# A decoder layer with routed experts: the gate's product in column groups, and the residual of the first round added outside TensorE

## The diff under test

Three things change. The gate's weights are no longer split: its tile is plain f32, 32 columns for each of the four feature tiles (8 used, the rest zero), and each feature tile's product goes to its own group of 32 rows of the PSUM bank, with x's parts read as f32. The four groups are added by the `fold` product, which now contracts 128 rows instead of 16. The gate's products follow the first up product instead of standing between its parts. Last, `add_x` goes: GpSimd adds x's two parts into `stage` ahead of time, VectorE adds `acc` to it, ScalarE makes the hi part from `stage` and VectorE the lo part. The load of the norm's residual into `stage` now waits until that is over.

```diff
-        w_gate = sb("w_gate", [P, KT * C * 16 + 112], F32R)
-        row_space = sb("row_space", [64, S])
-        gate_t = row_space[0:16, :]
-        w_rows = row_space[32:64, :]
-        fold = sb("fold", [16, 8])
+        w_gate = sb("w_gate", [P, KT * C * GW])          # GW = P // KT = 32
+        gate_t = sb("gate_t", [P, S])
+        w_rows = sb("w_rows", [32, S])[:]
+        fold = sb("fold", [P, 8])
...
-        ORDER = [("gate", 0), ("h0", 0), ("h1", 0), ...
+        ORDER = [("h0", 0), ("gate", 0), ("h1", 0), ...
...
 load_res(i), for each t
-                    if i:
-                        apart(sp, s_out[t], 16 * i, s_passed["sp"])
+                    apart(sp, s_xt, KT * i + t + 1, s_passed["sp"])
...
 GpSimd, ahead of the variances of sequence i
+                if t == 0:
+                    for m in range(KT):
+                        if i:
+                            pool.wait_ge(s_xload[m], 16 * 2 * i)
+                            pool.wait_ge(s_out[m], 16 * i)
+                        else:
+                            pool.wait_ge(s_lo, len(pieces) - FIRST)
+                        pool.tensor_tensor(stage[:, m, :], xt[0][:, m, :].bitcast(F32), xt[1][:, m, :].bitcast(F32),
+                                           ALU.add).then_inc(s_xsum, 1)
...
 ScalarE
-                act.wait_ge(s_slot, filled(c, ("gate", 0)))
-                act.activation(gate_t, bank(c, ("gate", 0))[0:16, :], ACT.Copy).then_inc(s_gatecopy, 1)
 ... after the first unit's h0:
+                        if u == 0 and m == 0:
+                            act.wait_ge(s_slot, filled(c, ("gate", 0)))
+                            act.activation(gate_t[:], bank(c, ("gate", 0))[:], ACT.Copy).then_inc(s_gatecopy, 1)
...
-                        act.wait_ge(s_acc, c * KT + m + 1)
-                        act.activation(xt[0][:, m, :], acc[m][:], ACT.Copy).then_inc(s_xhi, 1)
+                        act.wait_ge(s_sum, i * KT + m + 1)
+                        act.activation(xt[0][:, m, :], stage[:, m, :], ACT.Copy).then_inc(s_xhi, 1)
...
 TensorE, gate_and_up
-                    at = (j * KT + k) * 16
-                    for b in range(2):
-                        mm = pe.matmul(bank(c, ("gate", 0))[:], w_gate[:, at:at + P], xt[b][:, k, :],
-                                       start=(k == 0 and b == 0), stop=(k == KT - 1 and b == 1))
-                    if k == KT - 1:
-                        mm.then_inc(s_slot, 1)
...
                     up_k(c, 0, 0, k)
+                for b in range(2):
+                    for k in range(KT):
+                        at = (j * KT + k) * GW
+                        mm = pe.matmul(bank(c, ("gate", 0))[GW * k:GW * (k + 1), :], w_gate[:, at:at + GW],
+                                       xt[b][:, k, :].bitcast(F32), start=(b == 0), stop=(b == 1),
+                                       skip_group_check=True)
+                mm.then_inc(s_slot, 1)
...
-            def add_x():
-                for m in range(KT):
-                    for part in range(2):
-                        pe.matmul(acc[m][:], ident[:], xt[part][:, m, :], start=False, stop=False)
...
                 if j == 0:
-                    add_x()
                     last_dn(c)
...
 VectorE, end of a first round
-                    for m in range(KT):
-                        dve.wait_ge(s_xhi, i * KT + m + 1)
-                        dve.tensor_tensor(xt[1][:, m, :], acc[m][:], xt[0][:, m, :].bitcast(F32),
-                                          ALU.subtract).then_inc(s_xt, 1)
+                    for m in range(KT + 1):
+                        if m < KT:
+                            dve.wait_ge(s_xsum, i * KT + m + 1)
+                            dve.wait_ge(s_acc, c * KT + m + 1)
+                            dve.tensor_tensor(stage[:, m, :], stage[:, m, :], acc[m][:], ALU.add).then_inc(s_sum, 1)
+                        if m:
+                            dve.wait_ge(s_xhi, i * KT + m)
+                            dve.tensor_tensor(xt[1][:, m - 1, :], stage[:, m - 1, :], xt[0][:, m - 1, :].bitcast(F32),
+                                              ALU.subtract).then_inc(s_xt, 1)
```

More of the change, by code:

```diff
@@ L944, in feed_forward @@
     WB = 3
+    GW = P // KT
     LASTU = UNITS - 1
@@ L990, in feed_forward @@
         ring = [ctx.enter_context(nc.psum_tensor(f"ring{m}", [P, S], F32)) for m in range(4)]
-        ORDER = [("gate", 0), ("h0", 0), ("h1", 0), ("h0", 1), ("z0", 0), ("z1", 0), ("h1", 1), ("z0", 1), ("z1", 1)]
+        ORDER = [("h0", 0), ("gate", 0), ("h1", 0), ("h0", 1), ("z0", 0), ("z1", 0), ("h1", 1), ("z0", 1), ("z1", 1)]
         for u in range(2, UNITS):
@@ L1033, in feed_forward @@
         s_gsplit = sem("s_gsplit")
+        s_xsum = sem("s_xsum")
+        s_sum = sem("s_sum")
         s_xhi = sem("s_xhi")
@@ L1184, in _ @@
             for t, value in ((half[:], -0.5), (zero[:], 0.0), (scratch, 0.0), (fold[:], 0.0),
-                             (least[:], 2.0 ** -126), (pick[:], 0.0), (gate_t, 0.0)):
+                             (least[:], 2.0 ** -126), (pick[:], 0.0)):
                 step(pool.memset(t, value))
@@ L1189, in _ @@
             pool.memset(half[:], -0.5).then_inc(s_prep, 1)
-            mark(fold[:], ALU.not_equal, 0, [[-1, NE]], 1)
-            mark(fold[:], ALU.not_equal, -NE, [[-1, NE]], 1)
+            for k in range(KT):
+                mark(fold[:], ALU.not_equal, -GW * k, [[-1, NE]], 1)
             step(pool.affine_select(out=least[:], in_=least[:], compare_op=ALU.is_ge, fill=0.0, base=0,
@@ L1202, in _ @@
             for n in range(B * TT):
-                t = n % TT
+                i, t = divmod(n, TT)
+                if t == 0:
[7 more added lines that the diff above has]
+                                           ALU.add).then_inc(s_xsum, 1)
                 apart(pool, s_var, n + 1, s_passed["pool"])
@@ L1442, in link @@
                 dve.wait_ge(s_link, count[0])
-            link(dve.memset(w_gate[:].bitcast(mybir.dt.uint32), 0))
+            link(dve.memset(w_gate[:], 0.0))
             dve.wait_ge(s_const, 16 * 4)
-            wg = w_gate[:, 0:C * KT * 16].rearrange("p (a n) -> p a n", n=16)
+            wg = w_gate[:].rearrange("p (a n) -> p a n", n=GW)
             raw = h[:, 0, 0:C * KT * NE].rearrange("p (a n) -> p a n", n=NE)
-            link(dve.tensor_copy(wg[:, :, 0:NE], raw))
-            dve.tensor_tensor(wg[:, :, NE:16], raw, wg[:, :, 0:NE].bitcast(F32), ALU.subtract).then_inc(s_gatew, 1)
+            dve.tensor_copy(wg[:, :, 0:NE], raw).then_inc(s_gatew, 1)
             dve.wait_ge(s_gatew, 1)
```

## The computation

```python
res = xt
for j in range(2):                                  # C = 2 rounds
    gate = xt @ Wg[j] + bg[j]                       # 8 logits for each token
    _, ids = jax.lax.top_k(gate, 6)
    in_top = jax.nn.one_hot(ids, 8).sum(-2) > 0
    w = jax.nn.softmax(jnp.where(in_top, gate, -jnp.inf), axis=-1)
    h = einsum('th,nhe->nte', xt, Wup) + bup        # 6 experts, E = 256
    h = silu(einsum('nte,nef->ntf', h, Wsw) + bsw) * h
    eo = einsum('nte,neh->nth', h, Wdn) + bdn
    out = einsum('nth,tn->th', eo, w[:, :6])
    sh = swiglu((xt @ Wsu + bsu).reshape(-1, 2, E)) # 2 shared units
    out = out + sh.reshape(-1, 2 * E) @ Wsd + bsd
    xt = res + out
x = layernorm(x + xt)
```

## The kernel as it stood

| | before |
|---|---|
| median of three executions | 1479.13 us |
| the profiled execution's own time | 1478.71 us |
| its span in the trace | 1477.0 us |
| PE busy | 1397.8 us (95%), 6856 matmuls |
| DVE busy | 868.4 us (59%) |
| ACT busy | 537.9 us (36%) |
| POOL busy | 182.1 us (12%) |
| gate products, hi and lo (L1296) | 13.3 and 13.1 us, 32 each |
| identity products, hi and lo (L1389) | 6.4 and 6.3 us, 16 each |

### One profiled run, no edit

One profiled execution on the slowest core, in us unless ns is written; L12 is line 12 of the kernel. 1 busy time (PEld: TensorE's weight loads), 2 busy tenths in 40 slices (PEclk: granted clock), 3 DMA queues, 4 the chain that ended last, 5 costly groups with the idle time before them and its releaser, 6 DMA issues.

```text
span 1477.0 us, 18738 instructions
## 1 busy us (share of the span) xinstructions
PE 1397.8 (95%) x6856; PEld 1127.8 (76%) x6856; DVE 868.4 (59%) x1938; ACT 537.9 (36%) x1185; POOL 182.1 (12%) x200
## 2 busy tenths in 40 slices
PE   7889989988998869999999999999999999999997
PEld 5667867876876657888888888888888888888885
DVE  5666576576667659755456545547454555544655
ACT  2783585287279235323122113213123212212321
POOL 2322131132122125500000000000000000000000
PEclk9999989999999979999999999999999999999999
DMA  7613740770382044300011100010200101100100
GB/s 262 188 36 108 228 108 30 219 195 23 113 249 58 1 130 129 101 29 29 15 58 58 43 0 11 33 57 1 89 12 1 37 9 56 65 37 1 34 10 28
DMA packets 50988, 106.75 MB, mean 72 GB/s; under 512 B 6049, under 2 KB 11937, under 8 KB 49233
## 3 DMA queue, kind: packets, MB, share of 16 engines
q1 hardware_dynamic: 50896, 105.56, 23.5%
HBM read 73.99 MB, written 31.56 MB: 71 GB/s over the span
## 4 chain that ended last, share of the span: by engine, by line
PE 62%; DVE 1%; ACT 0%; DMA 0%; issue 0%; SPq 0%; POOLq 0%; POOL 0%; DVEq 0%
PE acc L1343 24%; PE ring L1272 24%; PE ring L1332 12%; PE ring L1296 1%; PE ring L1319 1%; PE acc L1389 1%; PE acc L1362 0%; DMA stage<-in_Wsu 0%; PE ring L1414 0%; DVE stats L1543 0%; DVE stage L1539 0%; DVE h_lo L1484 0%; DVE g_lo L1503 0%; DVE h L1497 0%; SPq L1128 0%
## 5 line engine op out<-in xcount | busy, mean ns | idle before, releaser
L1245 ACT ACTIVATE ring<-ring,b_sw 128x512 f32<-128x512 f32 x128 | 84.7, 662 | 386.1 <-PE ring L1332 386.0
L1497 DVE TENSOR_TENSOR h<-h,ring 128x512 f32<-128x512 f32 x128 | 87.5, 684 | 215.8 <-ACT ring L1245 215.8
L1272 PE MATMUL ring<-x_parts_hi,w_up_hi 128*128 128x512 f32 x512 | 201.6, 394 | 1.5 <-DVE w_up_lo L1455 1.1
L1272 PE MATMUL ring<-x_parts_lo,w_up_hi 128*128 128x512 f32 x512 | 200.4, 391 | 0.0
L1272 PE MATMUL ring<-x_parts_hi,w_up_lo 128*128 128x512 f32 x512 | 199.6, 390 | 0.0
L1231 ACT ACTIVATE h<-ring,b_up 128x512 f32<-128x512 f32 x128 | 88.3, 690 | 216.2 <-PE ring L1272 199.2
L475 ACT ACTIVATE a_probs<-a_probs,a_ntop 128x512 f32<-128x512 f32 (+3 forms) x256 | 140.6, 552 | 29.1 <-DVE a_ntop L812 25.4
L808 DVE CUSTOM_DVE_ANT_0 a_probs<-a_s,a_dist 128x512 f32<-128x512 f32 (+3 forms) x256 | 110.2, 486 | 59.8 <-PE a_s L662 58.7
L1483 DVE CAST h_hi<-h 128x512 fp32r<-128x512 f32 x128 | 54.5, 426 | 128.2 <-ACT h L1231 128.2
L1272 PEld LDWEIGHTS ring<-x_parts_hi,w_up_hi 128*128 128x128 f32 x512 | 96.3, 188 | 23.5 <-DVE w_up_lo L1455 1.8
L1272 PEld LDWEIGHTS ring<-x_parts_hi,w_up_lo 128*128 128x128 f32 x512 | 96.4, 188 | 20.6
(11 more groups left out here) (213 smaller groups left out, 2711.7 us busy)
## 6 DMA issues: line engine op xcount, KB each, us to landing
qk_parts<-a_nat SPq DMA_DIRECT2D x32, 512.0 KB, 3.0
a_stack_q<-qk_parts SPq DMA_DIRECT2D x48, 256.0 KB, 5.1
a_stack_k<-qk_parts SPq DMA_DIRECT2D x48, 256.0 KB, 6.5
wb<-expert_weights SPq DMA_DIRECT2D x48, 256.0 KB, 3.4
a_probs_t<-in_xt SPq DMA_DIRECT2D x4, 1024.0 KB, 5.0
a_x<-in_x SPq DMA_DIRECT2D x4, 1024.0 KB, 8.4
x_rows<-a_x SPq DMA_DIRECT2D x16, 256.0 KB, 6.2
stage<-x_rows SPq DMA_DIRECT2D x16, 256.0 KB, 4.7
```

What stands on the lines that cost most here:

```text
L1245: act.activation(z[:], z[:], ACT.Silu, bias=b_sw[:, sw_of(u), m:m + 1]).then_inc(s_silu, 1)
L1272: mm = pe.matmul(bank(c, (f"h{m}", u))[:], w_up[a][:, u, k, m * P:(m + 1) * P], xt[b][:, k, :], start=(k == 0 and n == 0), stop=(k == KT - ...
L1497: dve.tensor_tensor(h[:, m, :], h[:, m, :], bank(c, (f"z{m}", u))[:], ALU.mult).then_inc(s_zread, 1)
```

## Forecast, written ahead of the run

TensorE was taken to bound the kernel from about 536 us on. The terms -1.6 + 1.2 + 0.8 + 0.4 summed to +0.8 us, so 1480.0 us, range 1477.0 to 1484.0.

## On the chip

Run time went down by 0.8%.

The changed kernel takes 1464.97 us (median of five executions, 1463.92 to 1470.55) against 1477.51 us before (five, 1476.59 to 1479.23): a ratio of 0.992, 95% interval 0.990 to 0.994. It is 12.5 us faster, where 1480.0 us and a range from 1477.0 to 1484.0 were forecast (0.8 us more than 1479.13, the median of the first three executions before).

The account below looks back on a forecast made before the run.

Parts of the forecast that it names:

- The step that failed: Feed-forward part: TensorE's matmuls follow every 0.23 us, almost nothing waits, so only shortening or interrupting that stream counts.
- The identity products: In each of four first rounds, dropping eight (1.87 us) gains only 0.4 us, as the next product needs g_lo; 1.6 in all.
- The longer way from acc to x's parts: One more VectorE operation makes TensorE wait for the last tile: 0.3 us a round, 1.2 us in all.
- the new residual path: Identity products dropped and x's parts made by the longer way: -1.6 us and +1.2 us.
- The gate in column groups: Gate's eight full-f32 products in four column groups: 1.83 us against 1.87 before, judged by attention's products; no gain.
- A change of product type: At the gate: an estimated 0.1 us for each of eight changes, 0.8 us in all.
- The 0.4 us at the start: At the start, two gate products no longer hide before the first weights: 0.4 us lost.
- The risk that was named: Gate's column groups overlap less than attention's: at half the overlap, eight gates cost 1.8 us more each, 1494 us.

## Looking back

### Why the prediction was wrong

**The main cause is where the operands start.** In the kernel before, h's and g's parts started 64 bytes off from the weights that they are multiplied with (counted in 256 bytes), because the gate's tile of 960 bytes lay between. The change moved that tile behind them, and the offset became 0. With 64 bytes of padding and nothing else changed, the kernel before took 1464.74 us, a ratio of 0.9918 (0.9895 to 0.994); the whole change gives 0.992 (0.990 to 0.994). The changed kernel with a 64-byte tile that moves them apart again took 1478.76 us, a ratio of 1.0013 (0.9997 to 1.0029).

**How it acts.** In these traces a float32r product of 512 columns follows the last one after 0.2267 us when both operands start at the same place relative to 256 bytes, and later otherwise. Mean distances from start to start, from the traces of all kernels that were run; the offset is the moving operand's start less the stationary one's:

| offset, bytes | us | seen in |
|---|---|---|
| 0 | 0.2267 | middle and down products of the padded kernel, also with every tile 64 bytes further on |
| 256 | 0.2275 | middle products, h's parts moved by 256 (0.2267 in the last seven steps of each twelve) |
| +64 | 0.2292 to 0.2298 | second rounds' down products before; middle and first rounds' down with the tiles 64 bytes too far |
| +64 | 0.2334 | identity products before, whose `ident` lay behind g's parts and so 64 bytes short of x's; 28 steps |
| -64 | 0.2332 to 0.2333 | middle and first rounds' down products before; second rounds' down with the tiles 64 too far |
| +32 | 0.2329, 0.2330 | middle products; second rounds' down products |
| -32 | 0.2334 | first rounds' down products |
| +128 or -128 | 0.2328 | down products, g's parts at a multiple of 2048 bytes |

The sign of the offset does not settle the size: at +64 the identity products are as slow as the others at -64. They follow slow down products there; whether that is why was not tested.

It is the relative start that counts: with everything moved by 64 bytes together the spacing stayed at 0.2267 us and the kernel took 1459.75 us beside 1474.84 us before, while g's parts at a multiple of 2048 with weights 128 bytes past one were slow, 1481.96 us in the one execution. Before the change, 1536 products stood at 0.2333 us and 768 at 0.2292. All at 0.2267 give 1536 x 0.0066 + 768 x 0.0025 = 12.1 us, against 12.5 us measured. TensorE's granted clock was 1.00 from 700 to 1450 us in every trace, fast or slow. What in the chip makes the difference was not shown.

The Trainium skill, page "SBUF — State Buffer", section "Operand start alignment", lets a float32 operand start at any multiple of four bytes and says of its rule: "This is about legality, not speed". That agrees: every start here is a multiple of 32 bytes, and the slow ones differ in time alone. The Trainium skill, page "TensorE: Matmul & The Clock Gate", section "Back-to-back issue gap", gives N / 2.4 + 2.5 ns for an isolated product, 216 ns for 512 columns, and about 131 ns for one in a sustained stream, with no term for addresses. The traces have streams at 0.227 us at best and 0.233 beside it, and the measurement decides.

**The step that failed** is the premise that the change counts only where it shortens or interrupts TensorE's stream. The prediction costed the products that the diff names, and took those that it does not name as unchanged, at "every 0.23 us". That the gate's tile changed its size and place, and so shifted the tiles behind it, got no term in the sum. The missing term is 12 us. The rounding to 0.23 left no room to see it, though the trace before already had 24 up products in 5.46 us beside 24 down products in 5.60, same shape, same type, nobody waiting.

**The terms that were summed came to little, as forecast, but not each as forecast.**
- The identity products were forecast to give back only 0.4 us of 1.87 in each of four rounds, since g_lo comes late. The traces show 0.3, with 1.41 us of waiting in their place. With them and the old way to x's parts put back, and the rest of the change kept, the kernel took 1466.28 us, no different from 1464.97.
- The longer way from acc to x's parts was put at 0.3 us a round; it took 0.5 in each of the four (twelve up products in 3.30 us instead of 2.81). The wait stands mostly before the third tile and not the last, since VectorE adds the last tile first.
- So the new residual path was forecast to gain 0.4 us over four rounds (-1.6 + 1.2), and it cost about 1.3: from the middle products of a first round to those of the second took 115.4 us with the whole change and 115.1 with the path undone. That sign was wrong.
- The gate in column groups was put at 1.83 us; it took 1.85 in all eight rounds. A change of product type cost 0.1 us, as estimated (steps of 0.32 and 0.34 us instead of 0.23), but there are two in a round and not one: 1.6 us, not 0.8.
- Not foreseen: the four small fold products and the step behind them fell from 7.9 to 6.5 us over eight rounds, and the step ahead of them from 0.32 to 0.23 us, 2.1 us in all. They fell with the gate's rewrite, also with the identity products back, and did not with the padding alone (7.9). The gate's rewrite as a whole changed nothing: from the middle products of a second round to those of the next first round it was 113.27 us with the whole change and with the padding alone.
- The 0.4 us at the start cannot be told apart. From the copy of the gate's weights to the first middle product it took 15.2 us before, 15.5 after, 16.2 with the padding alone and 17.0 with the identity products back.

Together these come to almost nothing. From VectorE's copy of the gate's weights to the last matmul's start the feed-forward part took 931.4 us before, 919.7 after, 919.1 with the padding alone and 919.9 with the identity products back. The forecast of +0.8 us for everything but the addresses stands against 0.6. That the sums lie so close is partly luck: the residual path was 1.7 us dearer than forecast, the gate's rewrite 0.8 us cheaper, and the start scatters by more than 1 us.

**The risk that was named**, that the gate's column groups overlap less than attention's, did not come true: 1.85 us for eight products, against 1.83 worked out from attention's.

### What to carry to other kernels

Where products of one shape and type follow each other at different distances with nobody waiting, look at where their operands start before looking at the code: in float32r streams like these, give moving and stationary tiles starts that agree in 256 bytes, and pad odd-sized tiles that lie between them. A change that resizes, adds or moves any tile also moves all that lie behind it, so measure it against the kernel before with the same padding, or its gain is put down to the wrong part. An operation on the busiest engine that stands in front of a late operand is worth only what it takes beyond that wait.

### What the runs showed of the hardware that was not expected

- The distance between products of 512 columns in float32r depends on the relative start of the two operands: 0.2267 us at 0, 0.2275 at 256, 0.2292 to 0.2298 for middle and down products at +64 but 0.2334 for identity products there, 0.2328 to 0.2334 at -64, -32, +32 and 128 bytes.
- A multiple of 2048 bytes for the one operand, with the other 128 bytes off, brings nothing: 24 down products took 5.59 us there.
- A changed offset needs some products to take effect: at 256 bytes the middle products behind slow down products took 0.227 to 0.231 us for five steps and 0.2267 from then on.
- In the executions profiled, the attention part ahead of the feed-forward part took between 532.4 and 536.3 us (the copy of the gate's weights) with the same code at the same addresses. That is 4 us which the changes do not account for; executions of the kernel before differ by more, 1471.54 to 1482.12 us in 17. So the feed-forward part was compared by itself. With every tile moved by 64 bytes the copy came at 530.4; whether attention gains from that was not tested.
